# Warm-up multiplies, an early table load and earlier first adj transfers in a GNN layer with layernorm

## The diff under test

TensorE issues ten transposes of the identity into an unused part of y_ps before it waits for the two weight matrices, and six more between the transposes of the weights and those of the first part of h. ScalarE gets one small Copy, from eps into std, after its third DMA issue, so that the load of its function table comes there; the wait for eps_set moves up to it. ScalarE's halves of the first four adj pieces are issued after parts 8, 13, 17 and 21 of h instead of 12, 17, 21 and 25. SyncE's issues and EARLY stay as they are.

```diff
--- before.py
+++ after.py
@@ -33,7 +33,8 @@
     [("P", 3), ("P", 3)], [("D", 3), ("W", 1), ("P", 3)], [("P", 3), ("W", 1), ("P", 3)], [("W", 3), ("P", 3)],
 ]
 EARLY = (26, 28)
-FIRST_LOADS = (12, 17, 21, 25)
+FIRST_LOADS = (8, 13, 17, 21)
+WARM = (10, 6)
 LAG = 2
 
 X_LOAD = 6
@@ -327,10 +328,18 @@
         @block.tensor
         def _(pe):
             pe.wait_ge(ident_step, 2)
+
+            def warm(count):
+
+                for i in range(count):
+                    nc.tensor.transpose(y_ps[:, (i % 2 + 2) * P:(i % 2 + 3) * P], ident[:, :], ident[:, :])
+
+            warm(WARM[0])
             pe.wait_ge(w_loaded, 32)
             for w in range(2):
                 last = nc.tensor.transpose(wT_ps[:, w * P:(w + 1) * P], w_nat[:, w, :], ident[:, :])
             last.then_inc(wT_done, 1)
+            warm(WARM[1])
 
             def turn_feat(g):
                 p, s, b, m = GROUPS[g]
@@ -434,6 +443,8 @@
             act.dma_start(w_nat[:, 1, :], w_user).then_inc(w_loaded, 16)
             act.dma_start(b_item_all[:, :], b_item.rearrange("(a n) -> a n", a=1).to_broadcast([P, P])
                          ).then_inc(b_loaded, 16)
+            act.wait_ge(eps_set, 1)
+            nc.scalar.activation(std[:, 0:1], eps[:, 0:1], ACT.Copy)
             act.dma_start(b_user_col[:, :], b_user.rearrange("(n a) -> n a", a=1)).then_inc(b_loaded, 16)
             act.wait_ge(feat_left_zeroed, 1)
             for q in range(3):
@@ -468,7 +479,6 @@
             for g in SPLIT:
                 if g + 2 >= NP:
                     split_h(SPLIT.index(g))
-            act.wait_ge(eps_set, 1)
             act.wait_ge(b_loaded, 32)
 
             def relu(n, rows, par):
```

## The computation

```python
def reference(x, adj, item_feat, W_item, b_item, W_user, b_user):
    h = item_feat @ W_item.T + b_item          # 10000 x 128
    b = x @ W_user.T + b_user
    return layernorm(x + relu(adj @ h + b))    # eps 1e-5, over the 128 features
```

## Where the time went without the edit

| what | value |
|---|---|
| median of 3 runs | 1216.76 us (1216.14 to 1217.9) |
| profiled execution, its own time / span | 1216.14 us / 1214.2 us |
| TensorE matmul busy | 1189.9 us (98%) |
| GpSimd busy | 1108.2 us (91%) |
| VectorE busy | 1080.0 us (89%) |
| ScalarE busy | 672.8 us (55%) |
| data moved | 416.61 MB, mean 343 GB/s |
| TensorE busy from 600 to 660 us | 60.00 us |
| TensorE busy from 40 to 50 us | 6.52 us |

### One profiled run, no edit

The page is one execution under the profiler, slowest core; times in us unless marked ns, Lnnn a source line. Parts: engine busy times, 40 slices in busy tenths (PEclk is TensorE's granted clock), DMA queues, the critical chain, the costliest instruction groups (busy, mean ns, idle before and its releaser), DMA issues.

```text
span 1214.2 us, 17415 instructions
## 1 busy us (share of the span) xinstructions
PE 1189.9 (98%) x4779; PEld 857.7 (71%) x4779; DVE 1080.0 (89%) x994; ACT 672.8 (55%) x635; POOL 1108.2 (91%) x348
## 2 busy tenths in 40 slices
PE   8899999999999999999999999999999999999996
PEld 7566767676767676767777776767676777776786
DVE  3889989898989898989899898989898989898974
ACT  5554655555555555555555656565555556565643
POOL 4789999999999999999999989898989999999995
PEclk9999999999999999999999999999999999999999
DMA  8999999999999999999999999999999999999983
GB/s 210 346 360 354 361 354 364 351 361 358 356 358 354 356 362 356 354 353 368 350 357 352 366 352 358 348 370 342 369 345 361 350 363 352 359 354 355 351 233 102
DMA packets 513206, 416.61 MB, mean 343 GB/s; under 512 B 16992, under 2 KB 508176, under 8 KB 513180
## 3 DMA queue, kind: packets, MB, share of 16 engines
q1 hardware_dynamic: 261636, 210.92, 54.3%
q10 hardware_dynamic: 251544, 205.37, 51.7%
HBM read 411.10 MB, written 5.12 MB: 343 GB/s over the span
## 4 chain that ended last, share of the span: by engine, by line
PE 52%; POOL 26%; issue 13%; DVE 3%; SPq 2%; ACT 1%; ACTq 1%; DMA 1%; POOLq 0%; DVEq 0%
PE acc L388 50%; POOL lows L322 26%; DVE adjT L587 2%; SPq L271 2%; ACTq L279 1%; DMA raw<-in_adj_dram 1%; ACT high L532 1%; PE acc L424 1%; PE y_ps L380 0%; PE xT_ps L371 0%; SPq L279 0%; PE acc L425 0%; DVE lows L593 0%; ACT xy L497 0%; DVE stats L617 0%
## 5 line engine op out<-in xcount | busy, mean ns | idle before, releaser
L322 POOL TENSOR_TENSOR lows<-adjT,high 128x1536 fp32r<-128x1536 f32 (+1 forms) x320 | 1086.9, 3435 | 72.8 <-ACT high L532 72.7
L587 DVE STREAM_TRANSPOSE adjT<-raw 128x1536 f32<-128x1536 f32 (+3 forms) x520 | 737.8, 1465 | 1.0 <-DMA raw<-in_adj_dram 0.3
L532 ACT ACTIVATE high<-adjT 128x1536 fp32r<-128x1536 f32 (+1 forms) x320 | 462.9, 1459 | 469.4 <-issue 187.6
L388 PE MATMUL acc<-high,h_high 128*128 128x512 f32 (+1 forms) x1200 | 544.3, 455 | 1.6 <-ACT high L532 1.6
L388 PE MATMUL acc<-high,h_low 128*128 128x512 f32 (+1 forms) x1200 | 463.5, 387 | 0.0
L388 PE MATMUL acc<-lows,h_high 128*128 128x512 f32 (+1 forms) x1200 | 336.9, 389 | 6.2 <-POOL lows L322 5.8
L388 PE MATMUL acc<-adjT,h_full 128*128 128x512 f32 (+1 forms) x720 | 335.6, 584 | 0.0
L388 PEld LDWEIGHTS acc<-high,h_high 128*128 128x128 f32 x1200 | 226.0, 188 | 88.1 <-issue 43.7
L388 PEld LDWEIGHTS acc<-high,h_low 128*128 128x128 f32 x1200 | 226.2, 189 | 84.5 <-issue 45.5
L388 PEld LDWEIGHTS acc<-lows,h_high 128*128 128x128 f32 x1200 | 221.3, 188 | 61.6 <-POOL lows L322 16.5
L388 PEld LDWEIGHTS acc<-adjT,h_full 128*128 128x128 f32 x720 | 134.3, 190 | 91.1 <-issue 76.3
(11 more groups left out here) (51 smaller groups left out, 245.1 us busy)
## 6 DMA issues: line engine op xcount, KB each, us to landing
raw<-in_adj_dram ACTq DMA_DIRECT2D x228, 448.0 KB, 9.1
raw<-in_adj_dram SPq DMA_DIRECT2D x228, 448.0 KB, 8.8
raw<-in_adj_dram ACTq DMA_DIRECT2D x228, 384.0 KB, 9.3
raw<-in_adj_dram SPq DMA_DIRECT2D x209, 384.0 KB, 9.3
raw<-in_adj_dram SPq DMA_DIRECT2D x19, 416.0 KB, 8.3
xy<-in_x_dram SPq DMA_DIRECT2D x19, 256.0 KB, 8.0
out_dram<-xy ACTq DMA_DIRECT2D x19, 256.0 KB, 8.5
raw<-in_adj_dram SPq DMA_DIRECT2D x12, 252.0 KB, 5.0
```

The lines of the kernel that those rows point to most:

```text
L322: nc.gpsimd.tensor_tensor(lows[:, lo:hi, 0:g, :], adjT[:, lo:hi, 0:g, :], high[s % HIGHS][:, :, 0:g, :].bitcast(FP32), ALU.subtract).then_ ...
L388: return nc.tensor.matmul(total, weights, moving[:, 0:g, :].rearrange("p g i -> p (g i)"), start=first, stop=final)
L532: nc.scalar.activation(high[s % HIGHS][:, :, 0:g, :], source, ACT.Copy).then_inc(high_done, 1)
L587: nc.vector.transpose(dst, raw[k % RAWS][:, 0:g, at + lo * Q:at + hi * Q].rearrange("p g (b i) -> p b g i", i=Q)).then_inc(turned, 1)
```

## Measured

Slower: a run takes 0.51% more time than it did.

The changed kernel is slower. Its median is 1224.14 us (1219.8 to 1224.75, five runs) against 1217.39 us for the kernel before, a ratio of 1.0051 (95% interval 1.0033 to 1.007). A second series of the same two kernels gave 1224.53 and 1217.88 us, ratio 1.0068 (1.005 to 1.0087). The profiled execution took 1219.8 us (span 1218.0 us), the fastest of the nine; a second trace, of an execution of 1223.44 us, has a span of 1221.6 us. The trace of the kernel before is of its fastest execution too, 1216.14 us.

A forecast was written before the change was run, and what follows sets the result against it. The prediction took TensorE, with no idle time in the adj stage, as the bound, so only the start could change: 1216.8 us less 1.6 (warm-up) less 1.2 (earlier transfers) gave 1214.0 us, range 1211.2 to 1216.8 us.

The forecast's parts named there:

- free DMA time is filled: Start, 15 to 20 us: ScalarE's earlier adj transfers were to use DMA time left free at a share of 0.74.
- what TensorE saves ahead of the first product reaches the end: Start, before the first product with adj: time saved there was to reach the kernel's end almost undiminished.
- The estimate of 1.6 us for the warm-up: First stage, 5 to 10 us: TensorE at full speed instead of about half, taken as 1.6 us gained.
- The stalls after 60 us: Adj stage: VectorE's 0.32 us wait removed, perhaps half of later stalls like TensorE's 1.01 us at 69.27 us; 1.2 us together.
- The table load: ScalarE's function table load, 1.28 us at 4.08 us: moving it earlier was to give nothing by itself.
- The counter-argument: Start: adj transfers delay item_feat, SyncE's issues slip by 4 us, first product later; about 1219.5 us, chance of slower 0.07.

## Afterwards

### Why the prediction was wrong

The prediction said 1214.0 us, faster by 2.8 us; the kernel takes 1224.14 us, slower by 0.51% (0.33 to 0.70%).

**Main cause.** The start of this kernel is limited by what its 16 DMA engines deliver, and the change put adj data that is needed late ahead of item_feat and of the first piece of adj, which are needed first, so that the first product with adj came later. With ScalarE's halves of the first four pieces issued 3 to 5 us earlier and nothing else changed, the kernel took 1220.45 us against 1217.64 (ratio 1.0022, 1.0009 to 1.0034), VectorE stood 3.89 us waiting for the first piece, and the first product began at 44.99 instead of 39.79 us. With the transfers put back where they were and the rest of the change kept, the kernel took 1219.96 us instead of 1224.14, 4.2 us less. The rest of the loss of 6.75 us goes with the warm-up, which alone gave 1220.28 us against 1217.64 (ratio 1.0013, 1.0001 to 1.0025); there too VectorE had to wait for the first piece, 2.29 us in its trace.

In a trace of the changed kernel in which the warm-up took, the last item_feat transfers landed 11.0 us after their issue instead of 5.8 us, TensorE waited up to 2.39 us at a time for them, VectorE waited 5.61 us for the first piece, the first product began at 47.84 us, 8.05 us late, and the span was 7.4 us longer. The queues show how. With only the transfers moved, ScalarE's queue carried 0.65 MB from 12 to 20 us, where it had carried nothing, and SyncE's, which carries all of item_feat and half of each piece, 1.21 instead of 1.73 MB. In the changed kernel these are 0.76 and 1.09 MB, and by 36 us the two queues together had moved less than in the kernel before since 12 us (5.6 against 6.0 MB).

**The step "free DMA time is filled" failed.** From 15 to 20 us the DMA engines had a share of 0.74, and this was read as room for the earlier transfers. The room was short: a quarter of 5 us at the 264 GB/s of a full stretch is about 0.34 MB (an estimate), ScalarE's first pair is 2 x 384 = 768 KB, and all four pairs are 3328 KB. And the engines' rate is not one number. With item_feat in flight the kernel before moved 237 to 264 GB/s in its full stretches from 5 to 30 us; adj alone went at 372 GB/s with both queues running (36 to 40 us) and, in the changed kernel, at 207 GB/s when SyncE's queue ran alone (45 to 50 us), with the engines as full. More of ScalarE's halves used to run beside SyncE's halves; moved forward they ran beside item_feat, at the low rate, and SyncE's halves were left to run alone for longer, at the other low rate (whether the single queue or its half of the partitions sets that rate, no run tells). From 36 to 50 us the changed kernel moved 3.55 MB where the one before moved 4.76. So free time in one slice was bought with slower transfers in two others. The Trainium skill, in "DMA: Bandwidth & Descriptors", section "Issuing engines are not separate DMA queues", says that transfers started by the scalar and the sync engine run on the same 16 DMA engines and interleave; the landing of SyncE's item_feat transfers, 5.8 us before and 8.0 us after only ScalarE's were moved up, agrees.

**The step "what TensorE saves ahead of the first product reaches the end" failed.** The estimate of 1.6 us for the warm-up was right in size where the warm-up took: with the warm-up and the table load but the transfers where they were, VectorE had finished part 26 of h at 34.3 us instead of 35.8 us. It was worth nothing, because the first piece of adj was not there: VectorE waited 5.91 us, the first product began at 44.79 us, and the time was 1219.96 us against 1217.64 (ratio 1.0008, 0.9996 to 1.0019). The profile before could have told: the last transfer of that piece was issued at 25.73 us and took 10.2 us, so it landed at 35.9 us, and VectorE's first transpose of adj began at 35.93 us without a wait shown. With the table load alone the same piece came 0.7 us later, and a wait of 0.72 us appeared at once. The absence of a wait was taken for slack.

**The warm-up also works against the transfers.** ScalarE's adj issues are placed after parts of h, so a faster first stage issues them sooner, at 18.56 or 19.02 instead of 20.23 us with FIRST_LOADS unchanged. In the changed kernel the first issue came at 14.20 us where the warm-up took and 17.07 us where it did not; the first product came at 47.84 and 42.78 us. The two halves of the change thus push the same way. By the medians the transfers alone cost 2.8 us and the rest 2.3 us, 5.1 us in all, and together they cost 6.75 and 6.65 us in two series; the ratios, 0.22% and 0.08% against 0.51% and 0.68%, lean the same way. That the parts make each other worse is thus likely, not shown. With the transfers where they were and the warm-up in effect, issues that came 1.7 us earlier went with a first piece that landed more than 4 us later (40.25 us against 35.9 us); the same exchange between the queues would do this. With the warm-up alone, ScalarE's queue moved 2.17 instead of 2.04 MB from 20 to 36 us and SyncE's 1.99 instead of 2.22 MB, which fits, but no run isolates it, and how much of it is the one and how much chance is not settled.

**A certain gain of the warm-up was assumed, and it is not certain.** Of seven traces of kernels with the same sixteen transposes, four show the first three transposes of item_feat at 0.55 or 0.62 us and three at 0.90 us. In the latter TensorE was idle for 0.58 to 0.97 us before them, in the former for 0.17 to 0.79 us, so the length of that gap does not tell them apart. Where it failed, the slow stretch could last longer than before: in one trace of the changed kernel transposes at 0.50 us for three began at 13.25 instead of 11.64 us. The Trainium skill, in "TensorE: Matmul & The Clock Gate", section "What's actually happening", says that the number of slow matmuls at the start of the same kernel varies from run to run; two traces of the changed kernel, 0.90 and 0.55 us, agree.

**The stalls after 60 us were not halved.** A gain of 1.2 us had been booked for a shorter backlog. VectorE's wait of 0.32 us at its third adj transpose did vanish, because VectorE came 2.78 us later; TensorE's wait of 1.01 us for a low half is 1.13 us in the changed kernel.

**The table load** was rightly taken for neutral: alone it gave 1217.24 us against 1217.64 (ratio 0.9989, 0.9979 to 0.9999).

**The counter-argument was the right one, with too small a price and chance.** It said that adj transfers share the engines with item_feat and delay it and SyncE's share of adj, at 1219.5 us and 7%. SyncE's issues slipped by 1.6 us in one trace of the changed kernel and not in the other (26.86 and 25.04 us against 25.25), not by 4 us; the larger part is in the landings, 15.9 instead of 10.2 us for the last transfer of the first piece.

**Delivery limits the start in both directions.** With all of the first piece issued early by ScalarE, the wait moved to item_feat and the kernel took 1222.88 us. With ScalarE's transfers later than before, after parts 16, 25, 28 and 29, the first product began at 39.24 us, but the second piece came 3.74 us late, TensorE stood for 7.55 us, and the kernel took 1221.6 us. Each order that was tried beside the warm-up moved the wait to another consumer, and none beat the kernel before. Whether some other order would was not tried.

### What to carry to other kernels

Where transfers share a pool of DMA engines that is nearly full, the question about an earlier transfer is not whether there is room in a slice of the profile but whose data it delays: list what lands in order of need, and keep the last-needed behind the first-needed, and the halves that run fast together side by side. An instruction that starts without a wait may be starting at the very moment when its data lands; before booking a gain upstream of it, look for the landing time, not for the wait. And an issue that is tied to a step of the computation moves when that step gets faster, so a speed-up upstream reorders the DMA traffic.

### What the runs showed of the hardware

- Sixteen transposes of the identity, from 1.54 to about 5.9 us, had raised TensorE's speed when item_feat came (6.0 to 6.9 us) in four traces and not in three, with the clock column at 1.00 in both; the durations (0.55 or 0.62 against 0.90 us for the first three transposes) were the only sign.
- After an idle stretch of 5.5 us TensorE came back at the lower of its two levels, 1.2 GHz: granted clock 0.50 from 45 to 50 us, and six products in full float32 took 3.83 us instead of 2.74 us.
- One queue that moved adj alone filled the DMA engines (share 113.2%) at 207 GB/s; both queues together filled them as well (107.3%) and moved 372 GB/s. SyncE's halves go to partitions 0 to 63 and ScalarE's to 64 to 127, so these traces do not tell whether the queue or the partitions set the rate. SyncE's queue with item_feat alone moved 246 GB/s (7 to 12 us, share 109.9%).
